# A chunked scan on one Trainium2 core: the lowest level of the scan moves from TensorE products to elementwise work on GpSimd

## The diff under test

The levels 1 to 6 are now worked in three full pairs, and the lone level is gone from TensorE, VectorE and GpSimd's scaling. Level 0, where an odd token takes from the even one before it, has no decay inside the source block, so it is one weight for each target and head: the product of B and C of neighbours times dt of the source times the target's decay. The diagonal and the neighbour weights are cut out of one product by masks (128 + 64 columns of GM), and one TensorE product with dt (DT2) makes both sets of weights, already transposed, in place of the transposition of W0. ScalarE copies them out (ETS, W1), GpSimd multiplies W1 by the decay, makes x times ETS, then the even tokens' x times W1, and adds that into the odd columns of Y. VectorE loses the diagonal's reduction and one scaling and one add. Core of the diff:

```diff
-TOP, SUF = PAIRS, PAIRS + 1
+SUF = PAIRS
 XSLOTS = SUF + 1
+HALF = P // 2
+DIAG, NEAR = PAIRS * P, (PAIRS + 1) * P
...
+def levels_of(j):
+
+    return 2 * j + 1, 2 * j + 2
+
+
 def constant_matrices():
 
 
     k, t = np.arange(P)[:, None], np.arange(P)[None, :]
     within, masks, reach = [], [], []
     for j in range(PAIRS):
-        lev = np.repeat([2 * j, 2 * j + 1], P // 2)
-        source = np.array(sources_of(2 * j) + sources_of(2 * j + 1))
-        target = np.array(times(2 * j, 1) + times(2 * j + 1, 1))
+        low, high = levels_of(j)
+        lev = np.repeat([low, high], HALF)
+        source = np.array(sources_of(low) + sources_of(high))
+        target = np.array(times(low, 1) + times(high, 1))
         within.append((k >> lev == source >> lev) & (k > source))
         masks.append((lev[:, None] == lev) & (source[:, None] >> lev + 1 == target >> lev + 1))
-    top = LEVELS - 1
-    within += [(k >> top == t >> top) & (k > t), k > t]
-    masks.append((k >> top == 0) & (t >> top == 1))
+    within.append(k > t)
+    masks += [k == t, k + 1 == 2 * (t % HALF) + 1]
...
+        XS_FLAT = [part(XSLOTS * RW_X + HEADS) for _ in range(2)]
+        XS = [flat[:, 0:XSLOTS * RW_X].rearrange("p (l c) -> p l c", l=XSLOTS) for flat in XS_FLAT]
+        DT2 = [flat[:, SUF * RW_X + DIN:] for flat in XS_FLAT]
         E = part(XSLOTS * P).rearrange("p (l c h) -> p l c h", l=XSLOTS, c=2)
         ETOT = [part(P).rearrange("p (c h) -> p c h", c=2) for _ in range(2)]
         E2 = [part(XSLOTS * HEADS).rearrange("p (l h) -> p l h", l=XSLOTS) for _ in range(2)]
-        GM = [part((PAIRS + 1) * P).rearrange("p (l t) -> p l t", l=PAIRS + 1) for _ in range(2)]
-        GD = [part(1) for _ in range(2)]
-        GJUNK = part(P)
+        GM = [part((PAIRS + 1) * P + HALF) for _ in range(2)]
+        SQS = part(P)
         BC_FLAT = part(2 * PAIRS * GW)
         BC = BC_FLAT.rearrange("p (w j c n) -> p w j c n", w=2, j=PAIRS, c=GT)
-        W0 = [part(P) for _ in range(2)]
+        W1 = [part(HALF) for _ in range(2)]
+        YN = part(HB * HALF).rearrange("p (b t) -> p b t", b=HB)
...
-        OFF, NEW = PAIRS + 1, PAIRS + 2
+        OFF, NEW = PAIRS, PAIRS + 1
...
-                    for half in range(2):
-                        lev = 2 * j + half
+                        sp.wait_ge(d_moved, d_of("mid", t - 2, j))
+                    for half, lev in enumerate(levels_of(j)):
...
-                def scaled(rows, out_slot, in_slot):
+                def scaled(slot):
+                    rows = XS[par][:, slot, 0:DIN].rearrange("p (a h) -> p a h", a=HD)
                     nc.gpsimd.tensor_tensor(
-                        out=XS[par][rows, out_slot, 0:DIN].rearrange("p (a h) -> p a h", a=HD),
-                        in0=E2[par][rows, out_slot, :].unsqueeze(1).to_broadcast([rows.stop, HD, HEADS]),
-                        in1=XS[par][rows, in_slot, 0:DIN].rearrange("p (a h) -> p a h", a=HD),
+                        out=rows, in0=E2[par][:, slot, :].unsqueeze(1).to_broadcast([P, HD, HEADS]), in1=rows,
                         op=ALU.mult).then_inc(x_scaled, 1)
 
                 pool.wait_ge(a_moved, a_of("pair", first, 1))
                 nc.gpsimd.tensor_tensor(
-                    out=E2[par][:, TOP:, :], in0=E[:, TOP:, par, :],
-                    in1=heads_of(DT, t).unsqueeze(1).to_broadcast([P, 2, HEADS]), op=ALU.mult).then_inc(e2_ready, 1)
-                pool.wait_ge(e2_ready, 4 * t + 1)
-                pool.wait_ge(a_moved, a_of("head", t))
-                if t > 1:
-                    pool.wait_ge(d_moved, d_of("mid", t - 2))
-                scaled(slice(0, 64), TOP, SUF)
+                    out=E2[par][:, SUF, :], in0=E[:, SUF, par, :], in1=heads_of(DT, t), op=ALU.mult).then_inc(e2_ready, 1)
 
                 for j in range(PAIRS):
                     pool.wait_ge(rows_in[par][j], 32 * (t // 2 + 1))
@@ -626,9 +627,9 @@
                         out=E2[par][:, j, :], in0=E[:, j, par, :], in1=XS[par][:, j, DIN:],
                         op=ALU.mult).then_inc(e2_ready, 1)
                     pool.wait_ge(e2_ready, 4 * t + 2 + j)
-                    scaled(slice(0, P), j, j)
-                pool.wait_ge(x_scaled, t * XSLOTS + 1)
-                scaled(slice(0, P), SUF, SUF)
+                    scaled(j)
+                pool.wait_ge(e2_ready, 4 * t + 1)
+                scaled(SUF)
...
+                    x = XBC[q % 2][:, 0:HB, cols_of(t)]
+                    nc.gpsimd.tensor_tensor(out=W1[par], in0=W1[par], in1=ET[t % 4][:, 0:HALF],
+                                            op=ALU.mult).then_inc(w1_ready, 1)
                     nc.gpsimd.tensor_tensor(
-                        out=Y[par], in0=XBC[q % 2][:, 0:HB, cols_of(t)],
-                        in1=ETS[par].unsqueeze(1).to_broadcast([P, HB, P]), op=ALU.mult).then_inc(y0_ready, 1)
+                        out=Y[par], in0=x, in1=ETS[par].unsqueeze(1).to_broadcast([P, HB, P]),
+                        op=ALU.mult).then_inc(yd_made, 1)
+                    pool.wait_ge(w1_ready, t + 1)
+                    if t > 0:
+                        pool.wait_ge(y0_ready, t)
+                    nc.gpsimd.tensor_tensor(
+                        out=YN, in0=bit(x, 0, 0)[:, :, :, 0], in1=W1[par].unsqueeze(1).to_broadcast([P, HB, HALF]),
+                        op=ALU.mult).then_inc(yn_made, 1)
+                    pool.wait_ge(yd_made, t + 1)
+                    pool.wait_ge(yn_made, t + 1)
+                    y = bit(Y[par], 0, 1)[:, :, :, 0]
+                    nc.gpsimd.tensor_tensor(out=y, in0=y, in1=YN, op=ALU.add).then_inc(y0_ready, 1)
...
-                    if t < 2:
-                        nc.scalar.activation(XS[par][64:, TOP, 0:DIN].rearrange("p (r d) -> p r d", d=DM),
-                                             ZERO[64:, 0:DM].unsqueeze(1).to_broadcast([P - 64, DIN // DM, DM]), ACT.Copy)
-                    nc.scalar.activation(XS[par][:, SUF, DIN:], heads_of(DT, t), ACT.Copy)
+                    nc.scalar.activation(DT2[par].rearrange("p (r h) -> p r h", r=2),
+                                         heads_of(DT, t).unsqueeze(1).to_broadcast([P, 2, HEADS]), ACT.Copy)
                     act.wait_ge(a_written, a + 1)
                     nc.scalar.activation(XS[par][:, SUF, 0:DIN], bank_of_a(a)[:, :], ACT.Copy).then_inc(a_moved, 1)
-
-                    act.wait_ge(gd_ready, t + 1)
-                    if t > 1:
-                        act.wait_ge(a_moved, a_of("turn", t - 2))
-                    nc.scalar.activation(W0[par].rearrange("p (r h) -> p r h", r=2),
-                                         heads_of(DT, t).unsqueeze(1).to_broadcast([P, 2, HEADS]), ACT.Copy,
-                                         scale=GD[par]).then_inc(w0_ready, 1)
                 if kind == "turn":
 
                     act.wait_ge(a_written, a + 1)
                     bank = bank_of_a(a)
                     nc.scalar.activation(BT[par], bank[:, 0:P], ACT.Copy)
+                    if t > 1:
+                        act.wait_ge(y0_ready, t - 1)
...
+                    nc.scalar.activation(W1[par], bank[:, 2 * P:2 * P + HALF], ACT.Copy)
...
-                    for slot in range(4):
+                    for slot in range(XSLOTS):
                         ins = sums(bank, slot * P, CONST[:, C_SUM + slot, :], da, P)
                     ins.then_inc(a_written, 1)
                     bank = bank_a(a + 1)
-                    sums(bank, 0, CONST[:, C_SUM + SUF, :], da, P)
-                    sums(bank, P, CONST[:, C_ONE, :], da, P)
-                    sums(bank, 2 * P, da, CONST[:, C_REACH + 4, 0:64], 64).then_inc(a_written, 1)
+                    sums(bank, 0, CONST[:, C_ONE, :], da, P)
+                    sums(bank, P, da, CONST[:, C_REACH + 4, 0:64], 64).then_inc(a_written, 1)
...
-                    pe.wait_ge(w0_ready, t + 1)
-                    nc.tensor.transpose(bank[:, P:2 * P], W0[par], ident()).then_inc(a_written, 1)
+                    pe.wait_ge(a_moved, a_of("head", t))
+                    pe.wait_ge(d_moved, d_of("head", t))
+                    nc.tensor.matmul(bank[:, P:2 * P + HALF],
+                                     lhsT=DT2[par], rhs=GM[par][:, DIAG:], start=True, stop=True).then_inc(a_written, 1)
                 if kind == "mid":
 
                     pe.wait_ge(d_moved, d_of("head", t))
-                    bank = bank_d(d)
-                    pe.wait_ge(x_scaled, t * XSLOTS + 1)
-                    for blk in range(HB):
-                        ins = nc.tensor.matmul(bank[:, blk * 64:(blk + 1) * 64],
-                                               lhsT=XS[par][:, TOP, blk * P:(blk + 1) * P],
-                                               rhs=GM[par][:, TOP, 64:], start=True, stop=True)
-                    ins.then_inc(d_written, 1)
                     for j in range(PAIRS):
-                        bank = bank_d(d + 1 + j)
-
-                        pe.wait_ge(x_scaled, t * XSLOTS + 2 + j)
```

(106 more changed lines are left out.)

## The computation

```python
x = xBC[..., :D_IN].reshape(b, l, HEADS, HEAD_DIM)
dt = jax.nn.softplus(dt + dt_bias)
A = -jnp.exp(A_log)
Lmat = jnp.exp(_segsum(dA))                 # decay from token s to token t, s <= t
Y_diag = jnp.einsum('bcthn,bcshn,bhcts,bcshp->bcthp', Ch, Bh, Lmat, x)
states = jnp.einsum('bcshn,bhcs,bcshp->bchpn', Bh, decay_states, x)
Y_off = jnp.einsum('bcthn,bchpn,bhct->bcthp', Ch, prev, jnp.exp(dA_cum))
y = _ssd(x * dt[..., None], dt * A, Bm, Cm) + D[None, None, :, None] * x
hg = y * jax.nn.silu(gate)
s = (hg * jax.lax.rsqrt(mean(hg * hg) + EPS) * norm_w) @ out_proj_w.T
```

## Baseline

| | |
|---|---|
| time, median of 3 runs | 464.87 us (464.27 to 466.56) |
| span of the profiled execution | 460.9 us |
| TensorE busy | 393.8 us (85%) |
| weight loads (overlap TensorE) | 324.7 us (70%) |
| VectorE busy | 320.3 us (70%) |
| ScalarE busy | 196.3 us (43%) |
| GpSimd busy | 216.4 us (47%) |
| mean granted TensorE clock | 0.958 |

### Profiler output for the unedited kernel

One profiled execution on the slowest core, in us unless ns is written; L12 is line 12 of the kernel. 1 busy time (PEld: TensorE's weight loads), 2 busy tenths in 40 slices (PEclk: granted clock), 3 DMA queues, 4 the chain that ended last, 5 costly groups with the idle time before them and its releaser, 6 DMA issues. The chain is left out here.

```text
span 460.9 us, 7502 instructions
## 1 busy us (share of the span) xinstructions
PE 393.8 (85%) x2440; PEld 324.7 (70%) x2440; DVE 320.3 (70%) x670; ACT 196.3 (43%) x484; POOL 216.4 (47%) x252
## 2 busy tenths in 40 slices
PE   0886877756999999898999999997999999999860
PEld 1664454626788798767789868876788899999740
DVE  5746946855957386959766559969765476666787
ACT  1236855062263635172364453362364523443510
POOL 3200378963350360906473803807372556746820
PEclk9998988896999999999999999999999999999976
DMA  8940026860374557434675637444575556967455
GB/s 284 308 128 0 33 106 195 260 217 2 134 217 137 170 176 233 171 102 162 201 234 182 193 110 222 149 134 157 198 237 190 178 173 213 311 191 259 123 193 182
DMA packets 56470, 81.41 MB, mean 177 GB/s; under 512 B 5136, under 2 KB 34832, under 8 KB 56304
## 3 DMA queue, kind: packets, MB, share of 16 engines
q1 hardware_dynamic: 54560, 75.82, 51.0%
q0 software_dynamic: 1872, 5.13, 3.0%
HBM read 64.37 MB, written 16.56 MB: 176 GB/s over the span
## 5 line engine op out<-in xcount | busy, mean ns | idle before, releaser
L607 POOL TENSOR_TENSOR ARENA<-ARENA 128x512 f32<-128x512 f32 (+1 forms) x80 | 104.7, 1317 | 5.0
L1040 PEld LDWEIGHTS BANK<-ARENA 128*128 128x128 f32 x736 | 86.9, 196 | 15.7 <-ACT ARENA L866 8.4
L1040 PE MATMUL BANK<-ARENA 128*128 128x128 f32 x736 | 88.4, 279 | 9.2 <-ACT ARENA L866 8.2
L661 POOL DMA_INDIRECT gate_rows<-ARENA x23 | 22.9, 995 | 135.8 <-DVE ARENA L1296 87.3
L1173 DVE SCALAR_TENSOR_TENSOR ARENA<-BANK,CONVC,ARENA 128x511 f32<-128x511 f32 (+2 forms) x72 | 53.7, 748 | 40.3 <-ACT ARENA L707 21.8
L932 PE MATMUL BANK<-ARENA,W_MAIN 128*128 128x512 f32 x160 | 73.8, 606 | 0.0
L1095 DVE TENSOR_TENSOR ARENA<-ARENA,BANK 128x256 f32<-128x256 f32 (+1 forms) x128 | 57.4, 448 | 8.1 <-POOL ARENA L675 3.3
L1095 DVE TENSOR_TENSOR BANK<-BANK,ARENA 128x512 f32<-128x512 f32 (+1 forms) x80 | 50.3, 639 | 6.3 <-PE BANK L981 3.8
L932 PEld LDWEIGHTS BANK<-ARENA,W_MAIN 128*128 128x128 f32 x160 | 30.3, 196 | 33.8 <-issue 33.8
L990 PE MATMUL BANK<-ARENA 128*128 128x128 f32 x384 | 48.5, 283 | 4.1 <-DVE ARENA L1192 2.4
L990 PEld LDWEIGHTS BANK<-ARENA 128*128 128x128 f32 x384 | 45.8, 197 | 4.8 <-DVE ARENA L1192 2.7
(11 more groups left out here) (127 smaller groups left out, 627.6 us busy)
## 6 DMA issues: line engine op xcount, KB each, us to landing
ARENA<-source_rows SPq DMA_DIRECT2D x96, 144.0 KB, 3.1
ARENA<-in_w_gate SPq DMA_DIRECT2D x23, 512.0 KB, 3.7
ARENA<-in_w_up SPq DMA_DIRECT2D x23, 512.0 KB, 4.6
ARENA<-in_w_down SPq DMA_DIRECT2D x23, 512.0 KB, 5.1
source_rows<-ARENA SPq DMA_DIRECT2D x16, 288.0 KB, 3.5
ARENA<-in_x SPq DMA_DIRECT2D x8, 512.0 KB, 6.2
ARENA<-x_by_expert SPq DMA_DIRECT2D x23, 129.0 KB, 5.0
ARENA<-gate_rows SPq DMA_DIRECT2D x4, 512.0 KB, 5.6
```

The source lines that it names most:

```text
L607: nc.gpsimd.tensor_tensor(out=XS[par][rows, out_slot, 0:DIN].rearrange("p (a h) -> p a h", a=HD), in0=E2[par][rows, out_slot, :].unsqueeze ...
L661: pool.indirect_dma_start(out=g_dram, out_offset=bass.IndirectOffsetOnAxis(ap=TOKENS[:, t:t + 1], axis=0), in_=FY[par], in_offset=None).th ...
L1040: ins = nc.tensor.matmul(bank[:, f * P:(f + 1) * P], lhsT=WEXP[:, slot, at:at + P], rhs=FXT[par][:, j, :], start=(j == 0), stop=(j == DK - 1))
```

## Timing with the edit

Run time stayed within half a per cent, up by 0.41%.

| | before | after |
|---|---|---|
| time, median of 20 runs each | 466.29 us (462.71 to 467.94) | 467.9 us (465.2 to 469.63) |
| ratio to before, 95% interval | | 1.0041 (1.0024 to 1.0058) |
| span of the profiled execution | 460.9 us | 465.5 us |
| TensorE busy | 393.8 us | 387.1 us |
| VectorE busy | 320.3 us | 309.5 us |

The change made the kernel 0.4% slower: small, but the interval is clear of 1. The forecast was 455.5 us, faster by 2%, and the range of 450 to 461.5 us does not hold the measured time. TensorE and VectorE do have less to do, as forecast, and all of it came back as standing time and as time at a lower clock.

A forecast was written before the change was run, and what follows sets the result against it. The prediction took TensorE at full granted clock to bound the stretch from 115 to 400 us. It summed 464.9 - 11 (TensorE's savings) + 1.4 (later Y in the last tile) = 455.3, said 455.5 us, range 450 to 461.5.

The forecast's parts named there:

- What TensorE saves: TensorE, 115 to 400 us stretch: net -0.73 us a tile, or -11 us over the 15 tiles before the last.
- GpSimd is idle more than half of the time and can be early with it: GpSimd, 115 to 400 us stretch: first Y comes 1.9 us later, but idle time lets it be made early.
- the scaling and the add of the top level: VectorE, each tile: a 128x256 multiply and add go; with other changes about a microsecond a tile off the path.
- The bank ring: TensorE's banks: one is freed one step sooner, which helps a little; no size given.
- The rival named in the forecast: Later Y holds VectorE, through banks TensorE: 484 us if every tile, 468 if half; chance of slower 0.09.
- The end: Last tile: Y is on the chain, +1.9 us less one VectorE add of 0.43, or +1.4 us.
- GpSimd's operations: GpSimd, each tile: loses a scaling, gains operations of 128x64, 128x256 and 128x256; a 256-column one about 0.75 us.

## Looking back

### Why the prediction was wrong

The main cause of the measured outcome: the change made Y, the running output of a tile, come late from GpSimd in 7 of the 16 tiles. VectorE stood for its first value 13.0 us instead of 3.3, TensorE stood for VectorE and for GpSimd, and its granted clock fell from 1.00 to 0.97 in the middle; this gave back all that TensorE saved. With the four GpSimd operations that make Y moved ahead of the scatter of an expert's rows in its program, and nothing else changed, the changed kernel took 453.1 us instead of 467.9. That move brings GpSimd's later work forward too. With only VectorE's wait for Y shortened by two operations, and GpSimd doing as much and as late as in the changed kernel (the neighbour term is left out of the output), it took 459.2 us.

- **What TensorE saves was right.** The forecast was 0.73 us a tile, from four products less and a two-pass product in place of a transposition, 11 us in all. With Y made early in both kernels they took 465.3 and 453.1 us, 12.1 us apart, give or take some 3 us. In the traces of these two the product of the new state in the 14th tile starts at 412.3 and 400.5 us, 11.8 us apart, so the gain arises in the middle, where it was looked for. (The two traces end only 8.0 us apart, because of the end, below; one is of the slowest run of the kernel with Y early and the other of the fastest run it is compared with.) That TensorE bounds the middle was right too.

- **The step that failed is "GpSimd is idle more than half of the time and can be early with it".** Idle time was read as readiness. In a tile near 210 us GpSimd idled 14.1 us, but behind an instruction that waited for VectorE: the scatter of an expert's rows. The scatter ran from 209.3 us, and only behind it did Y's operations begin, from 210.3 to 213.3 us. The row that showed this was in the trace of the kernel before: there GpSimd waited 14.3 us for VectorE ahead of the scatter, then made Y in 1.3 us, which VectorE took up at 213.58 us, 0.2 us behind. Y's lead in each tile was to be read there: 0.1 to 0.3 us in 7 of the 16 tiles, and 3.2 us or more in the other nine. The seven are the tiles in which VectorE then stood for Y.

- **The reordering on VectorE was passed over.** The forecast counted the scaling and the add of the top level only as work saved. The scaling was also what VectorE did while Y was being made: two scalings stood ahead of the first add, and now one does. Putting the second pair's scaling (0.69 us) ahead of that add, alone, took the changed kernel from 467.9 to 461.7 us. So Y came 1.7 us later, and at the same time its consumer had less to do until then.

- **The bank ring was taken for a small help.** One chunk less in a tile does free a bank a step sooner for the tile itself: TensorE's waits ahead of the new-state product, 6.5 us before, are gone. But waits came up at the expert's products behind it, which wait for the bank of the first pair, that is for VectorE's first two adds, that is for Y: 8.9 us in 5 places, up to 3.4 us, where it was 1.0. The banks were not the only way. Of TensorE's four stands of 2.5 to 3.7 us in the middle two ended with such a bank; one was for ScalarE, which waited for VectorE (3.2 us), and one for GpSimd's operation on the incoming state, which stands behind Y in its program (3.7 us, 1.0 before).

- **The clock was left out of the sum.** Each of the four stands was followed by a stretch at the lower clock: the mean granted clock was 0.79 from 192 to 200, from 212 to 220 and from 288 to 296 us, and 0.57 from 320 to 328 us. Before, TensorE stood for 1.85 us at most between 115 and 400 us, and the mean was 1.00. In the kernel after, TensorE stood 3.4 us from 317.9 us, and from 316 to 328 us the mean granted clock was 0.72; the same 12 us of the kernel before, in which TensorE stood for 1.2 us in all, had 1.00. The columns are the stretch, its length, the busy us (and instructions) of PE, PEld, DVE, ACT and POOL, the granted clock, the DMA share and GB/s, first after, then before:

```profile
316.00:328.00 12.00, 8.60 (x46) 7.81 (x45) 9.73 (x20) 1.25 (x4) 11.04 (x14) 0.72 0.17 55
```

```profile
316.00:328.00 12.00, 10.84 (x73) 9.42 (x72) 11.60 (x24) 2.99 (x10) 10.65 (x12) 1.00 0.28 104
```

  A mean of 0.72 says that over half of these 12 us went by at 1.2 GHz instead of 2.4. From 115 to 414 us the mean was 0.97, against 1.00 before and 1.00 from 115 to 400 us in the kernel with Y early. That is at most 0.03 x 299 = 9 us of TensorE's time, an estimate, since part of it fell where TensorE stood anyway. The expert products, with the same count and shapes, took 93.3 us, against 89.3 in the kernel with Y early, so some 4 us show in them over the whole span. How the loss divides between standing and clock was not measured apart. At its two levels the granted clock was 0.50 from 321 to 327 us, behind the stand of 3.4 us, and 1.00 from 300 to 312 us, with TensorE busy throughout. The Trainium skill, "TensorE: Matmul & The Clock Gate", Part 1, says that TensorE runs at half rate by default and that activity releases it; the two levels of this trace agree.

- **The rival named in the forecast was the right one, with too low a chance.** "The later Y holds VectorE, and through the banks TensorE" is what happened, in 7 of 16 tiles. It was priced at 484 us in full and at 468 us in half of the tiles (by its own terms, 8 x 1.9 us against 11 saved, 469), and 467.9 us was measured. That the number fits so well is in part luck: the loss did not come as 1.9 us in each of these tiles, but mostly as stands of 2.5 to 3.7 us in four of them and the lower clock behind. Slower had a chance of 0.09 and within 0.5%, where the result lies, 0.08; the room on GpSimd had been read from its busy time alone. How dear a late Y can be shows in the kernel before: with three such operations ahead of its Y, which made it 2.1 us later, it took 482.5 us, 17 us more.

- **The end.** Y's chain in the last tile did grow as forecast: in the chain that ended last the operations run from 441.77 to 444.69 us, 2.9 us against 1.25, so 1.7 us more where 1.9 was said. From the 14th tile's new-state product to the end it took 51.6 us, against 48.8 before, and 52.8 in the kernel with Y early. So at the end 2.8 to 4 us are lost, not 1.4. Moving Y could not bring them back, because in the last tile it changed nothing: the scatter (427.8 us) still stands ahead of Y there. From that scatter's start to the end it took 24.4 us before and 25.5 in both others. The rest, 1.8 and 2.9 us, lies ahead of it, and one transfer grew by about as much: the store of the last tile's source rows, which DMA then brings back sorted, took at most 2.9 us before (issued at 422.61, read back from 425.50), 4.86 us after and 6.09 with Y early. Why it took longer was not tested.

- GpSimd's operations were sized well: 0.76 and 0.74 us for 128x256, where 0.75 was said. VectorE was to lose about a microsecond a tile and lost 0.67 (10.8 us in all). The Trainium skill, "GPSIMD Engine Reference", section 3.1, measures 4497 ns for a two-input operation on 2048 columns, 2.2 ns each; by that rate alone 256 columns would be 0.56 us, an estimate below the trace, and the trace decides.

Not settled: how much of the loss went straight from GpSimd's later work to TensorE. With Y's last two operations kept but no longer waited for, the kernel took 459.2 us, and with Y ahead of the scatter, which makes that later work sooner too, 453.1; their intervals do not overlap. The 3.7 us stand for GpSimd's operation on the incoming state was still there in the first (3.85 us) and was 0.63 us in the second. So some of the 6 us between them went that way, but Y was earlier yet in the second, and no run parts the two.

### What to carry to other kernels

Before work is moved to an engine with idle time, look at what stands ahead of it in that engine's program and what that waits for: slack is the time between the operation's end and its first use, read tile by tile, and not the idle share. When an operation is taken away from a consumer, ask what it was hiding, and let the consumer first do what it can do without the late input. Here one move in program order turned a change of +0.4% into one of -2.7%, and the same move in the kernel before was worth nothing.

### What the runs showed that was not expected

- An engine busy 47% of the span passed on half of a delay of 2.1 us a tile: three more operations ahead of Y in the kernel before cost 17 us over 16 tiles (482.5 against 465.5 us).
- The indirect DMA for an expert's rows holds GpSimd 1.0 us each time (995 ns mean of 23 before, 992 after) beside its wait, so whatever stands behind it is 1.0 us later even when its inputs are long there.
- TensorE slowed in operations that did not change: the expert products (L1040, 736 of them) took 288 ns each after and 279 before, 93.3 against 88.4 us in all, with the same shapes. That is how the lower clock looks in the groups.
